# Earlier loads, two score groups in front, spread Wo products, copied accumulators, weights stored by partition and reciprocals on ScalarE in a transformer layer

**Profiler page.** The page is one execution under the profiler, slowest core; times in us unless marked ns, Lnnn a source line. Parts: engine busy times, 40 slices in busy tenths (PEclk is TensorE's granted clock), DMA queues, the critical chain, the costliest instruction groups (busy, mean ns, idle before and its releaser), DMA issues.

```text
span 2310.4 us, 26497 instructions; the slowest of 8 cores (2286.6 to 2310.4 us)
## 1 busy us (share of the span) xinstructions
PE 1821.7 (79%) x8746; PEld 765.1 (33%) x8746; DVE 1097.2 (47%) x1580; ACT 784.3 (34%) x1107; POOL 196.2 (8%) x332
## 2 busy tenths in 40 slices
PE   3455344658677777772989798999999999999997
PEld 1111111222222222221434343444444444444443
DVE  4423233344334554442376776865355355345444
ACT  2213223336474675742313122220222222222221
POOL 2000000110010100000011112220000000000000
PEclk9677677875888998995989899999999999999999
DMA  9213322473362632139855656569001001001001
GB/s 165 68 41 97 104 73 93 138 199 122 126 148 102 167 87 92 64 77 202 188 199 189 205 177 208 179 193 312 6 23 46 24 23 46 24 23 47 24 19 37
DMA packets 102768, 251.53 MB, mean 109 GB/s; under 512 B 13926, under 2 KB 44774, under 8 KB 102124
## 3 DMA queue, kind: packets, MB, share of 16 engines
q1 hardware_dynamic: 51516, 128.19, 18.1%
q0 software_dynamic: 48240, 109.07, 18.0%
q10 hardware_dynamic: 2880, 12.58, 1.7%
HBM read 216.21 MB, written 54.54 MB: 117 GB/s over the span
## 4 chain that ended last, share of the span: by engine, by line
PE 42%; DMA 21%; DVE 17%; issue 7%; ACT 7%; SPq 3%; POOL 1%; ACTq 1%; DVEq 1%; POOLq 0%
PE p_d L581 10%; PE p_u L568 10%; PE p_g L568 9%; DMA scr_w<-c_wq 8%; ACT b_pt L961 5%; PE p_acc L468 3%; DMA a_xt<-x 3%; SPq L1103 3%; PE p_pj L360 3%; PE p_acc L452 3%; DMA a_wst<-wgt 2%; DMA a_wst<-wut 2%; PE p_st L428 2%; PE p_trd L333 2%; DMA d_wu<-scr_w 1%
## 5 line engine op out<-in xcount | busy, mean ns | idle before, releaser
L961 ACT ACTIVATE b_pt<-p_st,a_bneg 128x1024 bf16<-128x1024 f32 (+1 forms) x320 | 302.9, 983 | 187.1 <-PE p_st L428 97.6
L452 PE MATMUL p_acc<-b_pt,a_V 128*128 128x512 bf16 (+3 forms) x640 | 182.7, 369 | 88.3 <-ACT b_pt L961 79.8
L844 DVE SCALAR_TENSOR_TENSOR d_h<-p_u,g_dcu,d_sg 128x512 f32<-128x512 f32 x128 | 95.9, 749 | 326.0 <-PE p_u L568 325.5
L568 PE MATMUL p_g<-d_wg,d_xqt 128*128 128x512 fp8e4 x1024 | 243.4, 381 | 4.0 <-ACT d_xqt L1028 4.0
L568 PE MATMUL p_u<-d_wu,d_xqt 128*128 128x512 fp8e4 x1024 | 242.3, 379 | 0.3 <-DMA d_wu<-scr_w 0.3
L581 PE MATMUL p_d<-d_wd,d_hqt 128*128 128x512 fp8e4 x1024 | 231.1, 379 | 1.0 <-ACT d_hqt L1028 1.0
L539 PE MATMUL p_mlp<-c_w2b,c_h1t 128*128 128x512 bf16 x1024 | 231.3, 388 | 0.0
L518 PE MATMUL p_h<-c_xn2t,c_w1b 128*128 128x512 bf16 x1024 | 224.6, 382 | 3.3 <-ACT c_xn2t L988 3.3
L1049 ACT ACTIVATE d_sg<-p_g,g_dcg 128x512 f32<-128x512 f32 x128 | 88.0, 687 | 310.3 <-PE p_g L568 310.3
L360 PE MATMUL p_pj<-a_xnt,a_wqkv 128*128 128x512 bf16 x512 | 140.4, 439 | 13.3 <-ACT a_xnt L919 13.3
L389 PE MATMUL p_nm<-a_sq,a_ind 128*32 128x512 bf16 x64 | 22.9, 445 | 162.2 <-ACT a_sq L937 162.2
(11 more groups left out here) (131 smaller groups left out, 1901.8 us busy)
## 6 DMA issues: line engine op xcount, KB each, us to landing
a_wst<-wgt POOLq DMA_DIRECT2D x32, 512.0 KB, 4.9
a_wst<-wut POOLq DMA_DIRECT2D x32, 512.0 KB, 4.6
a_wst<-wdt POOLq DMA_DIRECT2D x32, 512.0 KB, 5.1
c_x<-scr_x SPq DMA_DIRECT2D x32, 512.0 KB, 5.5
c_wst<-wgt SPq DMA_DIRECT2D x32, 512.0 KB, 5.4
c_wst<-wut SPq DMA_DIRECT2D x32, 512.0 KB, 5.2
c_wst<-wdt SPq DMA_DIRECT2D x32, 512.0 KB, 4.9
scr_w<-c_wq POOLq DMA_DIRECT2D x96, 128.0 KB, 4.6
```

Of the source, the lines that this page charges most:

```text
L452: mm = pe.matmul(p[:, side * 512 + lo:(side + 1) * 512], s_vb[:, v0:v0 + 128], s_pt[n % 3][:, side * 512 + lo:(side + 1) * 512], start=(kt ...
L568: mm = pe.matmul(p[n % 2][:], s_xqt[t % 2][:, k * 128:(k + 1) * 128], w8[:, k * INNER + oc * 512:k * INNER + (oc + 1) * 512], start=(k == ...
L844: v.scalar_tensor_tensor(h[:, oc * 512:(oc + 1) * 512], p_u[n % 2][:], s_dcu[:, t:t + 1], s_sg[n % 2][:], ALU.mult, ALU.mult).then_inc(d_h, 1)
L961: a.activation(s_pt[n % 3][:].rearrange("p (s q) -> p s q", s=2)[:, :, lo:512], p_st[n % 2][:].rearrange("p (s q) -> p s q", s=2)[:, :, lo ...
```

**Timings so far.**

| What | Before |
|---|---|
| time, median of 3 (lowest to highest) | 2311.71 us (2308.41 to 2409.59) |
| the profiled execution: time, span | 2312.09 us, 2310.4 us |
| spans of the eight cores | 2286.6 to 2310.4 us |
| PE, VectorE, ScalarE, GpSimd busy | 79%, 47%, 34%, 8% |
| mean granted TensorE clock | 0.896 |
| exponential (L961) | 320 instructions, 302.9 us busy, 187.1 us idle before |
| wait of PE for the squares (L389) | 162.2 us |
| sums of weights (loads of 512 KB) | 4.6 to 5.1 us from issue to landing |

**Computes.**

```python
n = layer_norm(x); q, k, v = split(n @ Wqkv + bqkv)
q, k = rope(q), rope(k)
p = softmax(causal(q @ k.T / 8))
x1 = x + (p @ v) @ Wo + bo
a = x1 + gelu(layer_norm(x1) @ W1 + b1) @ W2 + b2
x2 = layernorm(x + a)
g = silu(bitlinear(x2, w_gate)) * bitlinear(x2, w_up)
out = layernorm(x2 + bitlinear(g, w_down))
# bitlinear: w -> round(w / mean|w|) in {-1, 0, 1}, x -> 127 * x / max|x| rounded
```

**Modification.** In stage A each x tile is loaded two tiles ahead, after the normalization that frees its buffer, and the weight tiles of the sums are spread evenly over the jobs from the seventh on. The bounds of the scores, which the exponential uses as bias, are made quarter by quarter, and the first quarter's queries are read back before the stage ends. In stage B the scores of group n+2 are issued ahead of the values of group n, the last two diagonal key tiles of a pair share one group, the eighteen matmuls of a Wo tile are spread over the groups from the fifth on, VectorE copies the accumulators out and multiplies the copy, and all 32 pairs take their reciprocals as exp(-ln) on ScalarE (16 of 32 before). The 48 sums of weights of this stage move to the pairs 16 to 30: two, five or four for a pair. At the end of B four tiles of x1 are read back, normalized and transposed between the last Wo products. The four bf16 weights come in an order by partition, set on the host. The core of the diff:

```diff
-    wqkv_in = din("wqkv", [DM, 3 * DM])
-    wo_in = din("wo", [DM, DM])
-    w1_in = din("w1", [DM, INNER])
-    w2_in = din("w2", [INNER, DM])
+    wqkv_in = din("wqkv", [128, 8 * 3 * DM])
+    wo_in = din("wo", [128, 8 * DM])
+    w1_in = din("w1", [128, 8 * INNER])
+    w2_in = din("w2", [128, 32 * DM])
...
-    _pend, _w = [], iter(range(96))
+    WM_A = 48
+    _pend, _w, _bias = [], iter(range(WM_A)), []
...
-        if len(_pend) > 1:
-            a_order.append(("sq", *_pend[0]))
+        _due = [_p for _p in _pend if _p[0] <= _g - 2]
+        _pend = [_p for _p in _pend if _p[0] > _g - 2]
+        for _p in _due:
+            a_order.append(("sq", *_p[1:]))
         a_order.append((_job[0], _g, _job[1], _job[2]))
-        if len(_pend) > 1:
-            a_order.append(("nm", *_pend.pop(0)))
+        for _p in _due:
+            a_order.append(("nm", *_p[1:]))
+            if _p[2] == 7:
+                _bias = [("bd", _p[1]), ("bc", _p[1]), ("bias", _p[1])]
+        if _bias:
+            a_order.append(_bias.pop(0))
         if _job[0] == "qk":
-            _pend.append((_job[1], _job[2]))
+            _pend.append((_g, _job[1], _job[2]))
         if _c < 3:
...
-        if _c >= 1:
-            a_order += [("wm", next(_w)) for _ in range(1 + (_i % 3 == 0))]
+        if _c >= 1 or _i >= 6:
+            a_order += [("wm", next(_w)) for _ in range(1 + (_c >= 1 and _i in (4, 10)))]
     for _p in _pend:
-        a_order += [("sq", *_p), ("nm", *_p)]
+        a_order += [("sq", *_p[1:]), ("nm", *_p[1:])]
+    if _pend:
+        _bias = [("bd", 3), ("bc", 3), ("bias", 3)]
+    a_order += _bias
+    _w = iter(range(WM_A, 96))
+    wm_pairs = {_p: [next(_w) for _ in range(2 if _p < 24 else 5 if _p < 28 else 4)]
+                for _p in range(16, 31)}
...
-    b_groups = [(c, hp, kt) for c in range(4) for hp in range(8) for kt in range(4 * c + 4)]
-    b_last = {}
+    b_groups = [(c, hp, kt) for c in range(4) for hp in range(8) for kt in range(4 * c + 3)]
...
+    def b_parts(c, kt):
+        if kt < 4 * c:
+            return [(kt, 0, 0)]
+        if kt < 4 * c + 2:
+            return [(kt, (kt - 4 * c) * 128, (kt - 4 * c) * 128)]
+        return [(kt, 256, 256), (kt + 1, 384, 128)]
...
         def b_scores(n):
-            c, hp, kt = b_groups[n]
+            c, hp, kt0 = b_groups[n]
             p = p_st[n % 2]
-            if kt == 0:
+            if kt0 == 0:
                 pe.wait_ge(qt_ld[hp], 16 * (c + 1))
             if n >= 2:
                 pe.wait_ge(b_exp, n - 1)
-            lo = max(kt - 4 * c, 0) * 128
...
-            for side in range(2):
-                mm = pe.matmul(p[:, side * 512 + lo:(side + 1) * 512],
...
+            for kt, q0, lo in b_parts(c, kt0):
+                diag, w = kt >= 4 * c, 512 - q0
                 for side in range(2):
...
+                    s0 = side * 512 + lo
+                    mm = pe.matmul(p[:, s0:s0 + w],
...
+                if diag:
...
-            if kt == 0:
+            if kt0 == 0:
+                if pair == 0:
+                    pe.wait_ge(a_bias, 4)
                 if pair >= 2:
-                    pe.wait_ge(b_nrm, pair - 1)
-                if c and hp <= 4:
+                    pe.wait_ge(b_rel, pair - 1)
+                    pe.wait_ge(b_ln, 2 * (pair - 1))
+                if c and 1 <= hp <= 4:
                     pe.wait_ge(b_woev, 4 * (c - 1) + hp)
...
-        def b_out(t, pair):
+        def b_out(t, pair, first, last):
...
-            pe.wait_ge(b_nrm, min(pair, 32))
-            if t == 0:
-                pe.wait_ge(wo_ld, 16)
...
+            if first == 0:
+                pe.wait_ge(b_nrm, min(pair, 32))
+                pe.wait_ge(b_ln, 2 * min(pair, 32))
+                if t == 0:
+                    pe.wait_ge(wo_ld, 16)
+            for step in range(first, min(last, 18)):
+                h2, k = step // 9, step % 9 - 1
...
-            mm.then_inc(b_wo, 1)
+                if step == 17:
+                    mm.then_inc(b_wo, 1)
...
-            if c and hp < 4 and kt == 3:
-                b_out(4 * (c - 1) + hp, 8 * c + hp)
-        for n in range(len(b_groups)):
-            b_scores(n)
-            if n:
-                b_values_out(n - 1)
-        b_values_out(len(b_groups) - 1)
-        pe.wait_ge(b_exp, len(b_groups))
-        pe.wait_ge(wm_sum, 1)
-        pe.matmul(p_wm[:, 0:3], s_onesf[:], s_wac[:, 0:3], start=True, stop=True,
-                  skip_group_check=True).then_inc(wm_tot, 1)
-        pe.wait_ge(b_nrm, 32)
-        for qs in range(4):
-            if qs >= 2:
-                pe.wait_ge(b_woev, 12 + qs - 1)
-            b_out(12 + qs, 33 + qs)
...
+            if c and hp < 4 and kt >= 4:
+                per = -(-18 // (4 * c - 1))
+                b_out(4 * (c - 1) + hp, 8 * c + hp, per * (kt - 4), per * (kt - 3))
...
+        b_scores(0)
+        b_scores(1)
+        for n in range(len(b_groups)):
+            if n + 2 < len(b_groups):
+                b_scores(n + 2)
+            b_values_out(n)
+        pe.wait_ge(wm_sum, 1)
+        pe.matmul(p_wm[:, 0:3], s_onesf[:], s_wac[:, 0:3], start=True, stop=True,
+                  skip_group_check=True).then_inc(wm_tot, 1)
+        for qs in range(4):
+            c_transpose(qs)
+            if qs == 0:
+                pe.wait_ge(b_nrm, 32)
+            if qs >= 2:
+                pe.wait_ge(b_woev, 12 + qs - 1)
+            b_out(12 + qs, 33 + qs, 0, 18)
+        pe.wait_ge(b_woev, 16)
+        pe.wait_ge(wm_done, 1)
         for c in range(4):
...
         def b_norm(pair):
             c, hp = pair // 8, pair % 8
-            p, r = p_acc[pair % 2], s_sum[pair % 2]
-            if c < 2:
-                v.wait_ge(b_rc, pair + 1)
-            else:
-                v.wait_ge(b_pv, b_last[pair] + 1)
-                v.wait_ge(b_nrm, pair)
-                dv.inc(v.tensor_copy(r[0:64, :], p[64:128, 0:512]))
-                chained(v.tensor_copy(r[64:128, :], p[0:64, 512:1024]))
-                chained(v.reciprocal(r[:], r[:]))
+            p, r, pv = p_acc[pair % 2], s_sum, s_pv
+            v.wait_ge(b_pv, b_last[pair] + 1)
+            v.wait_ge(b_nrm, pair)
+            dv.inc(v.tensor_copy(pv[0:64, :], p[0:64, 0:512]))
+            v.tensor_copy(pv[64:128, :], p[64:128, 512:1024]).then_inc(b_rel, 1)
+            v.wait_ge(dv.sem, dv.n)
+            v.wait_ge(b_rel, pair + 1)
+            v.wait_ge(b_rc, pair + 1)
             if hp == 0 and c >= 2:
                 v.wait_ge(b_wo, 4 * (c - 1))
-            a = s_attn[c % 2][:, hp * 512:(hp + 1) * 512]
-            dv.inc(v.tensor_mul(a[0:64, :], p[0:64, 0:512], r[0:64, :]))
-            v.tensor_mul(a[64:128, :], p[64:128, 512:1024], r[64:128, :]).then_inc(b_nrm, 1)
+            v.tensor_mul(s_attn[c % 2][:, hp * 512:(hp + 1) * 512], pv[:], r[:]).then_inc(b_nrm, 1)
...
+        v.wait_ge(a_bias, 4)
         for pair in range(32):
             if pair:
                 b_norm(pair - 1)
             if pair >= 8 and pair % 8 < 4:
                 b_evac(4 * (pair // 8 - 1) + pair % 8, pair)
-            if pair < 30:
-                for j in [next(wm_next, None) for _ in range(1 + (pair % 5 < 3))]:
-                    if j is not None:
-                        wm_tile(j)
+            for j in wm_pairs.get(pair, ()):
+                wm_tile(j)
         v.wait_ge(wm_red, 96)
         wac = s_wac[:].rearrange("p (w j) -> p w j", w=3)
         chained(v.tensor_reduce(s_tiny[:, 0:3], wac, AX.X, ALU.add))
         v.tensor_copy(s_wac[:, 0:3], s_tiny[:, 0:3]).then_inc(wm_sum, 1)
         b_norm(31)
+        c_prep(0)
...
         for qs in range(4):
             b_evac(12 + qs, 33 + qs)
...
+            if qs < 2:
+                c_prep(2 + qs)
+        v.wait_ge(c2_rs, 1)
...
-            if pair >= 2:
-                a.wait_ge(b_nrm, pair - 1)
+            a.wait_ge(b_nrm, pair)
...
-        a.wait_ge(a_bias, 1)
-        late = {b_last[pair] + 2: pair for pair in range(16)}
+        a.wait_ge(a_bias, 4)
+        late = {b_last[pair] + 2: pair for pair in range(31)}
         for n in range(len(b_groups)):
             b_exp_of(n)
             if n in late:
                 b_recip(late[n])
+        b_recip(31)
...
+        a.wait_ge(sx1_st, 16 * 16)
+        for i in range(2):
+            a.wait_ge(sx01_st[i], 16 * 8)
...
             if item[0] == "qk":
                 a_place(item[2], item[3])
-            elif item[0] == "lnA":
-                a_load_x(item[1])
...
+            elif item[0] == "lnB" and item[1] + 2 < NT:
+                a_load_x(item[1] + 2)
+            if item[0] == "qk" and item[2] == 3 and item[3] == 0:
...
+                for i in range(2):
+                    sp.wait_ge(rp_st[i], 128 * 2)
+                for hp in range(8):
+                    b_load_q(0, hp)
...
+        sp.wait_ge(wm_red, 96)
+        c_load_x1(0)
+        c_load_x1(1)
         for t in range(12, 16):
             b_store(t)
             if t + 2 < NT:
                 b_load_x(t + 2)
```

(194 more changed lines are left out.)

47 lines of the change are left out of this document (7 added, 40 removed).

**After the run.** New time over old: 0.9403, so faster.

The changed kernel takes 2172.65 us (median of 4 runs, 2168.82 to 2174.13). The ratio to the kernel before is 0.9403, with a 95% interval of 0.9379 to 0.9427, so it is faster by some 138 us; the forecast was 2045 us.

What follows compares the result with a forecast made beforehand. Before stages C and D no engine is full and program order sets the time: 2312 - 150 (stage A) - 85 (B) - 35 (between B and C) = 2042 us. Predicted 2045 us, between 1975 and 2120 us.

Steps and rivals of the forecast that it cites:

- this mechanism: Stage A: an x tile's load stands on the chain, one every 35.5 us for three jobs; loading two tiles ahead removes it.
- both terms of its sum: Stage B: 110 us saved by spread Wo, about 25 us lost to weight sums in pairs 24 to 27.
- Stage A, forecast 150 us: Stage A: about 100 us saved from the second quarter on, 35 in the first, 15 from bounds and query loads.
- 6 us a job: Stage A: expected pace with x loads two tiles ahead, against 35.5 us for three jobs before.
- the placing DMAs: Stage A: eight DMAs on SyncE's queue, about 1 us each, expected to hold the pace at 6 us a job.
- The other failed term: Stage A, first quarter of tokens: about 35 us saved.
- Attention, forecast 85 us: Stage B: 110 us saved less about 25 us lost.
- The forecast's own figures: Stage B, last quarter: plain pair 18.3 us, pair with a Wo tile 26.1 us, either 19 to 20 us after.
- The forecast's strongest way to no gain: Placing DMAs hold stage A, sums stall last-half Wo pairs 14 us each, reciprocals cost 30 us: about 2300 us.
- Behind attention, forecast 35 us: Between B and C: tiles prepared earlier save some 50 us, of which 15 is given back.
- the 15 us for W1 and W2: Between B and C: 15 of the 50 us saved given back because W1 and W2 still have to land.

**Why the direction was right and the time 128 us too low.**

The kernel got faster mainly because the x tiles of the first stage no longer stand on the chain: with them alone asked for late again, the kernel lost 94 of its 138 us. The forecast had this mechanism. It went wrong in all three stretches: in the first and the last it took a wait away and did not price what stood right behind it, and in attention it mis-sized both terms of its sum.

**Stage A, forecast 150 us, measured 97.5.** The forecast counted 35 us for the first quarter of tokens, 100 us for the jobs of the other three and 15 us for the end; measured were 12, 77 and 8 us. It said 6 us a job with the x loads off the chain, held by the placing DMAs. The 24 jobs of the second and third quarters, those with an x tile for every three jobs, took 208 us (138.54 to 346.41 us), 8.7 us a job. The step that failed was to take the placing DMAs for the next limit: it was the loads of the weight sums, which GpSimd asks for behind the row statistics. With those asked for early and nothing else changed, the first exponential moved from 417.68 to 353.76 us, and these jobs took 6.1 us each (133.95 to 281.38 us). That this is the forecast's pace is luck: in that run no placing DMA is on the chain of these jobs.

The other failed term is the first quarter: it ended only 12 us earlier (150.3 to 138.5 us). A part of that is the weights by partition, which the forecast gave no price: they delayed the third x tile, whose load took 26.34 us and not 8.45. With the weights by row the first job started at 35.85 us instead of 52.21, and the first quarter ended at 130.4 us. So 8 of the 23 missing us are the layout; where the other 15 are was not tried.

The Trainium skill bears on this ("DMA: Bandwidth & Descriptors", section "Queues, rings and completion order"): each DMA engine takes turns between queues packet by packet. The trace fits that, as far as the packets that the profile counts are those of the section, which no run shows: the same 6.29 MB went as 1440 packets, some 4.4 KB each, in place of 10400 of 0.6 KB, the weights landed sooner (17.6 against 25.9 us at the median for the parts of 512 KB) and the x tile on the other queue later.

**Attention, forecast 85 us, measured 41.4.** The forecast was 110 us from the Wo product spread over the pairs, less 25 us for the weight sums in the four pairs of the last quarter that carry a Wo tile. Both terms were mis-sized. For the loss the mechanism was right and the size too small: with 12 of these sums moved to other pairs, three of the four pairs fell from 34 to 21 us, and attention by 37.8 us. The gain is then 41.4 and 37.8 us, some 79 us and not 110. The forecast's own figures do not give 110 either: four pairs from 26.1 to 19.5 us and four plain pairs from 18.3 to 19.5 us are 22 us in the last quarter, and as much in two more quarters makes 65 us. The second quarter gained 27 us, the third 23 us and the first, which was not counted, 12 us; the last lost 21 us, and with the 12 sums moved it gained 17 us. Two sums were left in each of the third quarter's pairs with a Wo tile, which took up to 20.0 us (565.32 to 585.34 us between two evacuations); what these cost was not tried.

The forecast's strongest way to no gain let the reciprocals of the last 16 pairs load ScalarE by 30 us. Back on VectorE they made the kernel 34 us slower. On ScalarE they do cost the eight plain pairs of the last two quarters 14 us in all, but they save 39 us in the eight pairs with a Wo tile.

**Behind attention, forecast 35 us, measured 4.4, and 1 us in the mean of the eight cores.** The forecast took the early x1 tiles as 50 us saved, less 15 us because W1 and W2 still have to land. The first MLP matmuls did start early, 46 us after the last exponential and not 75, but the first GELU waited for a store of 24.3 us that ran beside the loads of W1 and W2. That was not the cause either: with those loads held back until the stores had landed, the store took 3.2 us, the GELU's wait fell from 22.1 to 1.1 us, the next wait grew from 18.7 to 36.4 us, and the ratio was 0.9412 against 0.9403. TensorE goes on only when VectorE has normalized the seventh tile of x1, and over the cores this came 168 to 174 us after the last exponential in the kernel before, 170 to 175 us in the changed one and 166 to 169 us with the loads held back (on the four cores whose clock was not lowered).

The step that failed is the 15 us for W1 and W2. In the changed kernel the last part of W2 landed 109 us after the last exponential, at 984 us (118 us after it in the kernel before). Until then the DMA engines were busy for 94% of the time (920 to 990 us), and VectorE stood 56.7 us for one tile of x1, whose load took 33.7 us. Only then came the 16 roundings of gated weights and the first MLP tile's evacuation, which stand ahead of the seventh tile in VectorE's program order and took another 61 us. With the loads held back the last part landed 115 us after the last exponential, and VectorE stood about as long for loads (61 against 63 us), mostly those of gated weights. This is read from the traces: no run loaded W1 and W2 earlier or changed that order, so how much each of the two is worth stays open.

The range reached 75 us above the forecast, to 2120 us. The three stretches fell short by 52, 44 and 31 us, all in the same direction.

**What to carry to other kernels.**

When a wait is taken off a chain, look for the next request that is issued behind the same point of program order: here one GpSimd queue entry, the weight tile behind the row statistics, took back 65 us. Work that is moved to fill idle time belongs where nothing waits for its engine: three of the sums in a pair with a Wo tile cost 13 us in three pairs of four, and the twelve moved to other pairs cost some 3 to 6 us in all. And removing a wait ahead of a fixed later point only moves it: find the later point first. Here it was some 170 us behind the last exponential in the kernel before as in the changed one.

**What was not expected of the hardware.**

Weights stored by partition, so in larger packets, slowed the other DMA queue: a 512 KB tile of x took 26.34 us beside weights in packets of 4.4 KB, and 9.75 us beside the same bytes in packets of 0.6 KB. A store of 512 KB took 24.3 us beside the loads of W1 and W2, and 3.2 us with those loads held back until it had landed.

TensorE's clock followed its gaps. In the changed kernel the granted clock was 0.50, the lower of its two levels, 1.2 GHz, from 1040 to 1050 us, where no matmul ran, 0.66 in the next 10 us, and 1.00, 2.4 GHz, from 1060 us on. In stage A it was 0.79 from 240 to 360 us, with TensorE busy for 64% of the time, and 0.91 from 240 to 340 us with the loads of the weight sums asked for early, with TensorE busy for 84%. There closed gaps came with a higher clock.
